# Scores of the first two steps moved into the last two bodies of the layer before

### Which function is being tuned?

```python
x = x + attn_mlp(layernorm(x))             # gated linear attention, then a SiLU MLP of width 352
x = x + graph(layernorm(x))
# graph: for each node c of 6
q = ew[c, 0] * (nodes[in_q] @ We[eq] + be[eq])
k = ew[c, 1] * (nodes[in_k] @ We[ek] + be[ek])
v = ew[c, 2] * (nodes[in_v] @ We[ev] + be[ev])
scores = einsum('bqhd,bkhd->bhqk', q @ Wq[c], k @ Wk[c]) / sqrt(16)
nodes[c] = act_w[c] * (softmax(scores) @ (v @ Wv[c])) @ Wo[c] + q
```

### Which lines change?

Units 0 and 1 of step 0's scores and maxima go into the body before the last, where k is not None: unit 0's scores ahead of the MLP's output product, unit 1's behind it, and the maxima ahead of and behind the MLP's sum. The last body keeps units 2 and 3 of step 0, at the earlier two places, and at the later two places takes units 0 and 1 of step 1. Phase 4 keeps units 2 and 3 of step 1. In the body before the last, the scores wait for `xT_ok`, the copy out of bank 2.

```diff
--- before.py
+++ after.py
@@ -63,6 +63,7 @@
 ORDER = (("x", 0), ("s", 0), ("s", 1), ("x", 1), ("x", 2), ("s", 2), ("x", 3), ("s", 3))
 IN, OUT = 3, 7
 EARLY = 4
+AHEAD = 2
 TAILS = {8: ITERS - 2, 18: ITERS - 1}
 TAIL_MEAN, TAIL_ROOT, TAIL_ROWS, TAIL_T = 4, 5, 6, 10
 
@@ -978,11 +979,11 @@
                     silu_gate(j, 0)
                     silu_gate(j, 1)
                     if k is None:
-                        maxes(stages(3)[2], 0)
+                        maxes(stages(3)[2], 2)
                     times_up(j, 0)
                     times_up(j, 1)
                     if k is None:
-                        maxes(stages(3)[2], 1)
+                        maxes(stages(3)[2], 3)
                 if k is not None:
                     dve.wait_ge(A["ss_ok"].sem, A["ss_ok"].at(k))
                     dve.tensor_scalar(ve2, ss, 1.0 / D, RMS_EPS, ALU.mult, ALU.add).then_inc(A["ve2_ok"].sem, 1)
@@ -1032,9 +1033,12 @@
                     n.then_inc(A["kvs_ok"].sem, 1)
                 if j is not None:
                     times_up(j, 2)
-                    if f is None and i is None and k is None:
-                        maxes(stages(3)[2], 2)
-                        maxes(stages(3)[2], 3)
+                    if f is None and i is None:
+                        if k is None:
+                            maxes(stages(EARLY)[2], 0)
+                            maxes(stages(EARLY)[2], 1)
+                        else:
+                            maxes(stages(3)[2], 0)
                 if i is not None:
                     dve.wait_ge(A["eg_ok"], i + 1)
                     dve.scalar_tensor_tensor(sg, sg, 1.0, bank[0][:, :], ALU.add, ALU.mult).then_inc(A["sg_ok"], 1)
@@ -1044,6 +1048,8 @@
                 if j is not None:
                     add_mlp(j)
                     if f is None and i is None:
+                        if k is not None:
+                            maxes(stages(3)[2], 1)
                         return
                     x1_stats(j)
                     dve.wait_ge(A["bn2"].sem, A["bn2"].at(j))
@@ -1291,11 +1297,11 @@
                 if z is not None and z.last and z.f >= LATE:
                     final_sum(z)
                     late_stats(z.f - LATE)
-                if s is not None:
+                if s is not None and t > EARLY:
                     maxes(s, 0)
                 if m is not None:
                     transpose_maxima(m)
-                if s is not None:
+                if s is not None and t > EARLY:
                     maxes(s, 1)
                 if d is not None:
                     normalise(d)
@@ -1405,13 +1411,13 @@
                 if j is not None:
                     last = f is None and i is None and k is None
                     if last:
-                        scores(stages(3)[2], 0)
+                        scores(stages(3)[2], 2)
                         project_qk(stages(2)[1])
                     for m in range(2):
                         pe.wait_ge(A["si_ok"], j * MT + m + 1)
                         up(j, m)
                     if last:
-                        scores(stages(3)[2], 1)
+                        scores(stages(3)[2], 3)
                     pe.wait_ge(A["hid_ok"], j * MT + 1)
                     gate(j, 2)
                     pe.wait_ge(A["hid_ok"], j * MT + 2)
@@ -1428,11 +1434,16 @@
                     n.then_inc(A["hT_ps"], 1)
                 if j is not None:
                     if last:
-                        scores(stages(3)[2], 2)
+                        scores(stages(EARLY)[2], 0)
                         project_qk(stages(3)[1])
+                    elif f is None and i is None:
+                        pe.wait_ge(A["xT_ok"], e + 1)
+                        scores(stages(3)[2], 0)
                     mlp_out(j)
                     if last:
-                        scores(stages(3)[2], 3)
+                        scores(stages(EARLY)[2], 1)
+                    elif f is None and i is None:
+                        scores(stages(3)[2], 1)
                     if f is None and i is None:
                         return
                 if f is not None:
@@ -1712,7 +1723,8 @@
                             weights(x, k)
                     if s is not None:
                         for k in ss:
-                            scores(s, k)
+                            if t > EARLY or k >= AHEAD:
+                                scores(s, k)
 
                 burst((0,), (0, 1))
                 if t - TAIL_T in TAILS:
```

### What does the profiler show before the change?

The page is one execution under the profiler, slowest core; times in us unless marked ns, Lnnn a source line. Parts: engine busy times, 40 slices in busy tenths (PEclk is TensorE's granted clock), DMA queues, the critical chain, the costliest instruction groups (busy, mean ns, idle before and its releaser), DMA issues.

```text
span 1005.3 us, 26490 instructions
## 1 busy us (share of the span) xinstructions
PE 955.5 (95%) x9591; PEld 677.2 (67%) x9591; DVE 838.0 (83%) x1879; ACT 692.2 (69%) x1520; POOL 454.2 (45%) x883
## 2 busy tenths in 40 slices
PE   8898788889799999999999999999999999999995
PEld 4665555555577777777777777776777777777763
DVE  4467788865699989989989889989889989989896
ACT  4355566665477777777777777887777776776775
POOL 3632232224344454454454356666534335444455
PEclk9989999999899999999999999999999999999998
DMA  9100000002343443443443444444444344344321
GB/s 244 32 1 1 1 1 0 0 0 85 108 149 130 156 143 130 150 150 129 146 155 129 149 151 141 138 168 150 135 156 144 129 161 140 129 164 136 129 98 34
DMA packets 109527, 112.88 MB, mean 112 GB/s; under 512 B 23354, under 2 KB 83518, under 8 KB 109406
## 3 DMA queue, kind: packets, MB, share of 16 engines
q1 hardware_dynamic: 108478, 111.09, 32.9%
q0 software_dynamic: 128, 0.14, 0.2%
q10 hardware_dynamic: 800, 0.05, 0.1%
HBM read 6.90 MB, written 2.10 MB: 9 GB/s over the span
## 4 chain that ended last, share of the span: by engine, by line
PE 76%; DVE 9%; ACT 5%; issue 3%; POOL 2%; DVEq 0%; SPq 0%; DMA 0%; ACTq 0%; POOLq 0%
PE bank L1334 75%; DVE region L1192 1%; ACT region L727 1%; DVE region L1124 1%; DVE region L1077 1%; ACT region L740 1%; DVE region L1119 1%; ACT region L833 1%; DVE region L1112 1%; ACT region L857 1%; ACT region L748 0%; DVE region L1105 0%; DVE region L1006 0%; DVE region L961 0%; ACT L833 0%
## 5 line engine op out<-in xcount | busy, mean ns | idle before, releaser
L1192 DVE TENSOR_REDUCE region<-bank 128x2 f32<-128x512 f32 x768 | 493.6, 675 | 67.9 <-PE bank L1334 57.7
L857 ACT ACTIVATE region<-bank 128x512 f32<-128x512 f32 x768 | 406.5, 600 | 175.1 <-PE bank L1334 165.1
L1334 PE MATMUL bank<-st 64*128 64x256 f32 x3072 | 311.2, 326 | 6.5 <-DVE region L1192 5.3
L1334 PEld LDWEIGHTS bank<-st 64*128 64x128 f32 x3072 | 245.5, 192 | 21.9 <-DVE region L1192 7.4
L1334 PE MATMUL bank<-region 128*32 128x256 f32 (+5 forms) x3618 | 235.3, 372 | 10.4 <-ACT region L748 5.5
L1334 PEld LDWEIGHTS bank<-region 128*32 128x32 f32 (+3 forms) x3618 | 124.9, 115 | 88.3 <-issue 14.2
L628 POOL TENSOR_TENSOR mxp<-region,one_col 128x16 bf16<-128x16 f32 x96 | 20.9, 218 | 338.0 <-DVE region L1192 338.0
L1334 PE MATMUL bank<-mst,ones 64*128 64x512 bf16 x768 | 150.9, 387 | 0.5 <-ACT region L857 0.2
L609 POOL TENSOR_TENSOR hl<-qk,hl 128x512 fp32r<-128x512 f32 x96 | 122.6, 1277 | 7.5
L606 POOL TENSOR_TENSOR hl<-qk,one_col 128x512 fp32r<-128x512 f32 x96 | 100.0, 1042 | 10.4 <-ACT qk L822 10.2
L1334 PEld LDWEIGHTS bank<-mst,ones 64*128 64x128 bf16 x768 | 37.4, 93 | 84.9 <-issue 38.6
(11 more groups left out here) (194 smaller groups left out, 1220.1 us busy)
## 6 DMA issues: line engine op xcount, KB each, us to landing
st<-hl SPq DMA_DIRECT2D x384, 256.0 KB, 2.6
mst<-mrows SPq DMA_DIRECT2D x384, 4.0 KB
out<-xall SPq DMA_DIRECT2D x14, 128.0 KB, 2.5
xall<-in_L_attn_hidden_states SPq DMA_DIRECT2D x1, 768.0 KB, 8.3
cst<-in_constants SPq DMA_DIRECT2D x1, 514.5 KB, 4.0
xT<-in_L_ffn_Wq SPq DMA_DIRECT2D x1, 384.0 KB
xT<-in_L_ffn_Wk SPq DMA_DIRECT2D x1, 384.0 KB
xT<-in_L_ffn_Wv SPq DMA_DIRECT2D x1, 384.0 KB
```

Of the source, the lines that this page charges most:

```text
L857: act.activation(to, x_bank(x, k, e)[:, :].rearrange("p (j q) -> p j q", j=2), ACT.Exp).then_inc(B["exp_ok"], 1)
L1192: dve.tensor_reduce(mx[s.n % 2][:, to:to + 2], s_bank(s, k, e)[:, :].rearrange("p (j k) -> p j k", j=2), AX_X, ALU.max, negate=True).then_ ...
L1334: return pe.matmul(o, w, x, start=start, stop=stop, skip_group_check=skip)
```

### How fast was the old version?

| | |
|---|---|
| median of 3 runs | 1006.7 us (1006.14 to 1012.1) |
| profiled execution | 1007.08 us, span 1005.3 us, mean granted clock 0.986 |
| TensorE (PE) busy | 955.5 us, 95% |
| VectorE (DVE) busy | 838.0 us, 83% |
| ScalarE (ACT) busy | 692.2 us, 69% |
| GpSimd (POOL) busy | 454.2 us, 45% |
| chain that ended last | PE 76%, DVE 9%, ACT 5%, issue 3%, POOL 2% |
| PE busy in 250 to 260 us, granted clock | 8.42 of 10 us, 1.00 |
| PE busy in 260 to 270 us, granted clock | 7.27 of 10 us, 0.66 |
| PE busy in 270 to 280 us, granted clock | 9.13 of 10 us, 1.00 |
| PE busy in 280 to 290 us, granted clock | 10.00 of 10 us, 1.00 |

### Faster or slower?

About level: a run takes 0.46% less time than it did.

| | before | after |
|---|---|---|
| median of 20 runs | 1010.95 us (1005.51 to 1013.53) | 1004.28 us (1001.19 to 1009.78) |
| profiled execution | 1007.08 us, span 1005.3 us | 1003.2 us, span 1001.3 us |
| mean granted clock | 0.986 | 0.992 |
| PE busy | 955.5 us | 953.2 us |

The ratio of after to before is 0.9954, 95% interval 0.9935 to 0.9973. The medians are 6.67 us apart and the means (1009.86 and 1005.22 us) 4.64 us.

What follows compares the result with a forecast made beforehand. Before the steady phases TensorE idles, held by VectorE's maxima; behind them it is full. Phase 5 starting at 264.7 instead of 268.53 moves the end by 3.8 us: 1006.7 - 3.8 = 1002.9 us, range 1001.0 to 1005.9.

Steps and rivals of the forecast that it cites:

- The last body 1.1 us later: Last body: a maxima pair behind the previous MLP sum delays VectorE's gate products; final MLP sum about 1.1 us later.
- The third unit 2.5 us earlier: Phase 4: with half of step 1's scores already reduced, its third unit starts at about 260.7 instead of 263.19.
- The clock: Phase 4: at the upper clock its rest takes about 3.3 us, not 5.34; a fall loses about 1.5 us.
- the rows' transfer: Before phase 5: transpose near 261.6, transfer 2.64 us more, until 264.6; phase 5 starts at 264.7.
- The level: Whole kernel: 1006.7 us before, less 3.8, gives 1002.9 us, range 1001.0 to 1005.9.
- The rival, slower by a clock that falls in the last body: Last body: late gate products idle TensorE, clock falls; some 5 us against 3 gained, 1008.5 us; no separate chance.

### Why was the prediction right in direction, and where it missed?

The prediction was 1002.9 us, 3.8 us or 0.38% less than before, from three terms: the last body of the first layer ends 1.1 us later, step 1's third score unit starts 2.5 us earlier, and with the clock up phase 5 (the phase whose first product reads step 0's row maxima) starts 3.8 us earlier. Below, all stretches are counted from the common point, a group of transposes in the body before the last that the change doesn't touch. Phase 4 is the phase that follows the last body, and a step's scores come in four units; step 1's third is the first that phase 4 still makes after the change.

**The main cause of the faster time is the shorter wait for maxima in phase 4.** TensorE waited 1.58 + 2.52 = 4.10 us there for VectorE to empty score banks, and waits 1.47 us now, since half of step 1's scores are made and reduced before the last MLP product and sum are done. Step 1's third unit starts 18.84 us after the common point instead of 21.09: 2.25 us of the 3.17 us by which phase 5 moved (26.43 us before, 23.26 after). With only step 0's units moved it started at 19.67 us. The gain reaches the end: from phase 5 on both traces take 736.8 us.

The other 0.92 us lie between the third unit and phase 5 (5.34 us before, 4.42 after), where the clock fell before and did not after. How much the change is worth depends on that clock:

| common point to phase 5 | clock falls in phase 4 | clock stays up |
|---|---|---|
| before | 26.43 us | 24.46 us (waits filled with dummy products) |
| changed | 23.67 us | 23.26 us |
| gain | 2.76 us | 1.20 us |

Each is one trace. The 3.17 us compare the first entry with the last. The dummy products alone, with nothing moved, gave the kernel before 1.97 of them, so the shorter wait and the clock overlap and don't add up.

**The last body 1.1 us later: right size, by luck.** The prediction put it on VectorE: the pair of maxima behind the MLP sum of the body before the last would run into the last body's gate products. The trace has 1.14 us (first gate product at 7.01 us instead of 5.87, the final sum ending at 19.29 us instead of 18.15). But VectorE sat idle for 0.24 us ahead of that gate product, until ScalarE released it, and ScalarE had waited for TensorE. TensorE's own gate products came 1.04 us later (5.22 instead of 4.18 us), behind the two score units put ahead of them, 0.44 us each, and its last score unit of the last body 1.14 us later (16.86 instead of 15.72). So the price came through TensorE's list. The predicted route was close behind: VectorE's pair of maxima ended at 6.77 us (248.03), which by itself would have made the gate product some 0.9 us late (an estimate, from 6.77 and the 5.87 of before).

**The third unit 2.5 us earlier: right mechanism, 2.25 us.** The row itself moved from 263.19 to 260.10, but 0.84 us of that came from before the change's first instruction.

**The clock: a real term, sized too large.** The kernel before runs phase 4 at a granted clock of 0.60 (260 to 265 us: four score products 0.80 us and not 0.51). Filling its waits with dummy products made the way from the third unit to phase 5 3.48 us instead of 5.34: 1.86 us. The changed kernel can't collect that. When the clock stays up, TensorE runs into the wait for the maxima's rows, and gains 0.41 us over an execution in which it fell (23.26 against 23.67 us to phase 5). The prediction put about 1.5 us on it; that was mis-sized, because phase 4 then ends on the transfer.

**The step that failed: the rows' transfer.** The prediction took the 2.64 us of the DMA queue's row for the whole transfer and let phase 5 start 0.1 us behind its end, 22.6 us from the common point. It started at 23.26. The row itself ended 0.34 us earlier than forecast (22.16 us, forecast 22.5), but TensorE started 1.10 us behind it (263.42 and 264.52): together the 0.66 us between the 3.83 us forecast and the 3.17 us measured. The row holds the issuing of four transfers, and the last of them landed 1.64 us after its issue began, at 264.48. The trace of the kernel before had that number too, late in its chain that ended last:

```profile
983.95 1.64 DMA mst<-mrows
```

With the transpose put earlier in VectorE's list and the clock held up by dummy products, phase 5 came at 22.33 us, with the third unit at the same place, which shows that the transfer ended last. The Trainium skill, DMA: Bandwidth & Descriptors, section on the anatomy of one DMA, says in its row on the target-memory write receipt that the semaphore can't fire until the last byte is confirmed landed. That section describes transfers issued by GpSimd and this one is SyncE's; the trace agrees in so far as its DMA engines were last busy with the rows before 264.20 us and the landing is at 264.48. Most of the 1.10 us lies ahead of that, so the receipt is not what the prediction mainly left out.

**The level: luck.** The base was 1006.7 us, a median of three; the same kernel's median over twenty runs was 1010.95 us, over 1005.51 to 1013.53. The median after, 1004.28 us, lies in the range of 1001.0 to 1005.9 us, but single runs went up to 1009.78 us, and counted from 1010.95 the same range would be 1005.25 to 1010.15 us, with 1004.28 below it. The prediction gave the spread between executions no term. The medians fell by 6.67 us and the means by 4.64, and the traces show only 3.17 us as the work of the change. The ratio lies nearer: 0.9954 (0.9935 to 0.9973) was measured against 0.9962 forecast, and the 3.17 us of the traces are 0.9969 of 1006.7. A repeat of the changed kernel gave 0.9983 (0.9951 to 1.0014), an interval that holds 1, so the timed runs leave the size open. The change makes the kernel faster by well under 1%, for which the chance was put at 0.98.

**The rival, slower by a clock that falls in the last body: did not happen.** In both traces of the changed kernel the granted clock is 1.00 through the last body (240 to 260 us in one, 240 to 265 us in the other), and its last score unit takes 0.51 us (at 258.12 and at 263.13). The later gate products left TensorE no idle time there, since it was TensorE's own work that made them later.

### What carries over to other kernels?

Between two stages, look for work of the next stage whose results take long to be drained by a slower engine, and start its first pieces in the last slots of the stage before; the gain is the wait for the drain, less what the moved pieces push back there, on the engine that makes them as well as on the one that drains them. Before adding a clock gain to it, ask what ends last once the engine is fast again. Count a transfer from its last issue to its first reader (here 1.64 us and 0.04), not to the end of the queue's row, which shows the issuing. And where executions of one kernel differ by more than the effect, count from a common instruction ahead of the change to one behind it: here that gave 18.84 us to the third score unit in both traces of the changed kernel, while the spans of the same two profiles were 1001.3 and 1006.8 us.

### What did the runs show of the hardware?

**The same work, another clock.** Behind the same wait of 1.47 us, the same instructions ran at the upper level in one trace of the changed kernel and fell to the lower (1.2 of 2.4 GHz) in the next; with the maxima transposed earlier it had fallen within the third unit (0.72 us instead of 0.51). The Trainium skill, TensorE: Matmul & The Clock Gate, Part 1, on the clock gate, says of the slow matmuls at a kernel's start that the activity window runs freely and doesn't reset there, and calls the effect run-variable. These traces agree that the level varies from run to run, here in the middle of a kernel; why it does isn't shown by them.

**The 5 us that have nothing to do with the change.** Of seven profiles, four reach the common point at 241.26 to 242.35 us and three at 246.28 to 248.25, the changed kernel among both. Its two traces in the first layer, the early one first (busy time by engine, then granted clock, DMA share, GB/s):

```profile
68.00:72.00 4.00, 4.00 (x35) 3.76 (x34) 2.32 (x15) 1.08 (x2) 1.27 (x1) 1.00 0.00 0
72.00:76.00 4.00, 4.00 (x24) 2.80 (x23) 2.00 (x9) 2.12 (x4) 0.00 (x0) 1.00 0.00 0
76.00:80.00 4.00, 3.73 (x23) 2.30 (x23) 2.48 (x8) 3.64 (x10) 1.04 (x1) 1.00 0.00 0
```

```profile
68.00:72.00 4.00, 4.00 (x20) 4.00 (x21) 0.65 (x3) 1.08 (x2) 0.81 (x1) 0.50 0.00 0
72.00:76.00 4.00, 4.00 (x17) 3.48 (x17) 2.60 (x18) 0.00 (x0) 0.45 (x1) 0.50 0.00 0
76.00:80.00 4.00, 4.00 (x21) 2.59 (x19) 0.46 (x4) 1.32 (x2) 0.00 (x0) 0.74 0.00 0
```

The second has the lower level from 68 to about 78 us, where the first has the upper. Ahead of it TensorE had waited for GpSimd for 1.44 us in the one and 1.42 us in the other, and resumed at 67.37 and 67.43 us. Later in the same body the same products (`bank<-region 128*64 128x256 f32 x8`) start at 79.36 and at 84.36 us, and the two traces stay 5.0 us apart up to the common point.

So one such stretch makes 0.5% between two executions of the same kernel, in which TensorE is busy for 95% of the span. The other two late profiles have the lower level there too (0.50 in 68 to 76 us and in 72 to 76 us); the latest, with only step 0 split, had lost another 2 us before it. Whether the change alters how often that happens was not tried.
